# Cross attention: the second and third subtraction of the query split on GpSimd in place of VectorE

## What was changed

The functions that subtract move from VectorE's list to GpSimd's for halves three to eight. On GpSimd the first subtraction (`rest`) stands at the head of iteration i, ahead of the inverse standard deviation and the bias, and the second (`third_part`) at the second group. For half three they stand in the second and third group of iteration 0. `third_part` on GpSimd also waits until VectorE's earlier ones are done. Halves one and two stay on VectorE.

```diff
--- before.py
+++ after.py
@@ -1516,6 +1516,17 @@
                 nc.gpsimd.tensor_tensor(residual[:, n], residual[:, n], o_bias[:, :].rearrange(
                     "p (a d) -> p a d", a=1).broadcast_to([P, NT, D]), ALU.add).then_inc(s["biased"], 1)
 
+            def rest(n):
+                pool.wait_ge(s["p1"], n + 1)
+                nc.gpsimd.tensor_tensor(q[:, n % 2], q[:, n % 2], parts[:, n % 2, 0], ALU.subtract
+                                        ).then_inc(s["rest"], 1)
+
+            def third_part(n):
+                pool.wait_ge(s["p3"], n)
+                pool.wait_ge(s["p2"], n + 1)
+                nc.gpsimd.tensor_tensor(parts[:, n % 2, 2], q[:, n % 2], parts[:, n % 2, 1], ALU.subtract
+                                        ).then_inc(s["p3"], 1)
+
             def first_halves(k):
                 for n, at in ((0, 4), (1, 8), (2, 17)):
                     if k == at:
@@ -1554,15 +1565,22 @@
             for i in range(N + 3):
                 for g in range(NG):
                     if g == 0:
+                        if i >= 1 and half(i + 2):
+                            rest(i + 2)
                         if i >= 1 and half(i + 3):
                             invert_std("f", i + 3)
                         if half(i + 2):
                             bias(i + 2)
                     if g == 1:
+                        if i >= 1 and half(i + 2):
+                            third_part(i + 2)
                         if i == 0:
+                            rest(2)
                             invert_std("f", 3)
                         if i == 0:
                             normalise_f(4)
+                    if g == 2 and i == 0:
+                        third_part(2)
                     if g == 2 and half(i + 5):
                         normalise_f(i + 5)
                     if g == 3:
@@ -1722,8 +1740,6 @@
                         if x == 0 and (m == 0 or m == 4):
                             statistics("f", i + 3)
                         if g == 0 and i >= 1:
-                            if x == 0 and half(i + 2):
-                                rest(i + 2)
                             if half(i + 4):
                                 add_residual("f", i + 4, x)
                         if g == 1:
@@ -1731,13 +1747,7 @@
                                 invert_sums(i - 1)
                             if half(i - 2):
                                 add_residual("g", i - 2, x)
-                            if x == 0 and i >= 1 and half(i + 2):
-                                third_part(i + 2)
-                            if x == 0 and i == 0:
-                                rest(2)
                         if g == 2:
-                            if x == 0 and i == 0:
-                                third_part(2)
                             if x == 1 and half(i - 2):
                                 statistics("g", i - 2)
                         if g == 3:
```

## The computation

```python
def _L0_xattn_ref(x1, x2, Wq, bq, Wk, bk, Wv, bv, Wo, bo):
    ...
    q = x1 @ Wq.T + bq
    k = x2 @ Wk.T + bk
    v = x2 @ Wv.T + bv
    ...
    scores = jnp.einsum('bhnd,bhmd->bhnm', q, k) * scale
    attn = jax.nn.softmax(scores, axis=-1)
    o = jnp.einsum('bhnm,bhmd->bhnd', attn, v)
    o = o.transpose(0, 2, 1, 3).reshape(b, n, DIM)
    return o @ Wo.T + bo
...
x = _layernorm(x + _L0_attn_ref(...), axis=-1)
x = _layernorm(x + _L0_xattn_ref(x, ctx_1024, ...), axis=-1)
x = _layernorm(x + _L0_ffn_ref(x, ...), axis=-1)
```

## Baseline

| | |
|---|---|
| time, median of three runs | 914.63 us |
| time of the profiled execution | 909.7 us |
| its span | 907.6 us |
| TensorE (PE) busy | 803.5 us, 89% |
| VectorE (DVE) busy | 718.6 us, 79% |
| ScalarE (ACT) busy | 575.2 us, 63% |
| GpSimd (POOL) busy | 240.9 us, 27% |

### Profiler output for the unedited kernel

How to read it: one execution, slowest core, us unless ns; L and a number is a source line. 1 busy time by engine, 2 the same in 40 slices (tenths; PEclk the granted TensorE clock), 3 DMA queues, 4 the chain that set the end, 5 groups by cost and what they waited for, 6 DMA issues and landing times. The chain is left out here.

```text
span 907.6 us, 15876 instructions
## 1 busy us (share of the span) xinstructions
PE 803.5 (89%) x5384; PEld 363.3 (40%) x5384; DVE 718.6 (79%) x2018; ACT 575.2 (63%) x736; POOL 240.9 (27%) x285
## 2 busy tenths in 40 slices
PE   7958649999999999999999998889998988868695
PEld 4533213333333333333333342455454544443263
DVE  2869967899999999999999953565788675679797
ACT  2542236776766776676676668465687775549884
POOL 2000012122311222112311144422233321229066
PEclk9977758999999999999999999888899898979799
DMA  7566245221123221222221322787686664212023
GB/s 256 168 194 208 75 121 156 85 92 45 49 86 97 74 72 52 77 69 74 74 73 49 108 69 76 180 209 178 176 202 171 173 163 130 80 71 93 0 82 105
DMA packets 79514, 102.46 MB, mean 113 GB/s; under 512 B 26693, under 2 KB 57802, under 8 KB 76362
## 3 DMA queue, kind: packets, MB, share of 16 engines
q1 hardware_dynamic: 77514, 101.21, 38.0%
q10 hardware_dynamic: 1920, 0.25, 0.2%
HBM read 62.19 MB, written 34.54 MB: 107 GB/s over the span
## 5 line engine op out<-in xcount | busy, mean ns | idle before, releaser
L1329 ACT ACTIVATE tl_probs<-tl_scores_ps 128x1024 f32<-128x1024 f32 (+1 forms) x320 | 283.4, 939 | 148.0 <-PE tl_scores_ps L1085 147.8
L672 DVE CUSTOM_DVE_ANT_0 sa_unused<-sa_mx_ps,sa_mask 128x512 bf16<-128x512 f32 (+3 forms) x512 | 222.5, 485 | 26.8 <-PE sa_mx_ps L650 23.2
L650 PE MATMUL sa_mx_ps<-sa_k_aug,sa_q_aug 96*128 96x512 bf16 (+3 forms) x768 | 217.2, 343 | 23.8 <-DVE sa_part_max L672 11.9
L1085 PE MATMUL tl_scores_ps<-sa_q_aug,sa_k_aug 98*128 98x512 bf16 (+3 forms) x768 | 175.0, 330 | 9.8 <-SPq L855 6.2
L676 DVE TENSOR_REDUCE sa_part_max<-sa_mx_ps 128x1 f32<-128x512 f32 x256 | 164.3, 684 | 16.6 <-PE sa_mx_ps L650 15.8
L1539 POOL TENSOR_SCALAR_AFFINE_SELECT tl_probs<-tl_probs 128x512 f32<-128x512 f32 x128 | 79.6, 634 | 310.6 <-ACT tl_probs L1329 310.4
L1101 PE MATMUL tl_u_ps<-tl_probs,sa_v_aug 128*32 128x512 f32 (+3 forms) x1536 | 157.7, 498 | 1.0 <-POOL tl_probs L1539 0.7
L650 PEld LDWEIGHTS sa_mx_ps<-sa_k_aug,sa_q_aug 96*128 96x128 bf16 x768 | 66.6, 98 | 190.0 <-DVE sa_part_max L672 89.5
L1085 PEld LDWEIGHTS tl_scores_ps<-sa_q_aug,sa_k_aug 98*128 98x128 bf16 x768 | 67.6, 99 | 60.4 <-ACT tl_probs L1329 12.4
L1382 ACT ACTIVATE tl_probs<-tl_scores_ps 77x1024 f32<-77x1024 f32 x64 | 64.9, 1014 | 35.6 <-PE tl_scores_ps L1167 35.6
L1101 PEld LDWEIGHTS tl_u_ps<-tl_probs,sa_v_aug 128*32 128x32 f32 x1536 | 33.6, 108 | 65.6 <-issue 55.9
(11 more groups left out here) (171 smaller groups left out, 1038.8 us busy)
## 6 DMA issues: line engine op xcount, KB each, us to landing
u_self<-tl_u_sb SPq DMA_DIRECT2D x32, 256.0 KB, 2.2
q_parts<-pj_parts SPq DMA_DIRECT2D x8, 768.0 KB, 3.8
sa_q_aug<-q_parts SPq DMA_DIRECT2D x16, 384.0 KB
xq_parts<-tl_parts SPq DMA_DIRECT2D x8, 768.0 KB, 4.4
sa_q_aug<-xq_parts SPq DMA_DIRECT2D x16, 384.0 KB, 5.8
pj_xT<-in_xT SPq DMA_DIRECT2D x8, 512.0 KB, 5.1
sa_q_aug<-q_parts SPq DMA_DIRECT2D x16, 256.0 KB
residual<-in_x SPq DMA_DIRECT2D x8, 512.0 KB, 4.2
```

The source lines that it names most:

```text
L650: mm = pe.matmul(self.mx_ps[:, at_bank % self.NMAX, at:at + w], self.q_aug[0:ROWS, g, h, c * P:(c + 1) * P], self.k_aug[0:ROWS, g, k0:k0 + ...
L672: last = nc.vector.tensor_tensor_reduce(self.unused[:, at_bank % self.NMAX, at:at + w], scores_in, self.mask[:, TH - w:TH], 1.0, -3.0e38, ...
L1085: mm = pe.matmul(scores_ps[:, x, y, at:at + w], k_self[0:ROWS + 2, g, kb * P:(kb + 1) * P], q_self[0:ROWS + 2, g, 2 * x + y, half * TH + q ...
L1329: nc.scalar.activation(probs[:, (g * NU + u) % NBUF, 2 * x:2 * x + 2, 0:w], scores_ps[:, x, :, 0:w], ACT.Exp, scale=QK_SCALE).then_inc(sel ...
```

## A guess before measuring

The prediction took TensorE to set the pace of the cross attention. A loss of 6 us through ScalarE less a gain of 4 us from VectorE made +2 us on 914.6: 917 us, between 908 and 926.

## On the chip

Run time stayed within half a per cent, up by 0.5%.

With the two subtractions on GpSimd (the first, `rest`, and the second, `third_part`; the title's "second and third" are the parts that they lead to) the kernel takes 919.5 us (median of 20 runs, 913.25 to 925.51), against 914.69 us before (20 runs): ratio 1.005, 95% interval 1.0027 to 1.0073. It is slower by half a per cent, 4.8 us. The profiled execution of after has a span of 911.5 us, that of before 907.6 us.

A forecast was written before the change was run, and what follows sets the result against it.

The forecast's parts named there:

- What bounds the stage: Cross attention: TensorE sets the pace, 21.40 of 22 us busy in the stretch shown; it seldom waits for VectorE.
- The loss on ScalarE: Halves five and six: rest on GpSimd ends late, delaying ScalarE's second part; about 3 us lost in each.
- The delay of half six: Half six: GpSimd free at 680.2, rest ends at 682.6, ScalarE's second part starts 3.8 us later.
- the step: ScalarE's late second parts in halves five and six: about 3 us lost each, nothing net in the other four, +6.
- the other named half: Half five: rest ends at about 658.7, ScalarE's second part starts 3.5 us later, about 3 us lost.
- The gain from VectorE: Cross attention: 14.4 us of subtractions leave VectorE; no more than 4 us comes off the end.
- the two terms: Cross attention: +6 us lost through ScalarE's late second parts, -4 us gained from relieving VectorE.
- The length on GpSimd: Subtraction on GpSimd: 2.4 us, the length of the multiplication there, against about 1.2 us on VectorE.

## Afterwards

### Why the prediction was right, and where its sizes were off

The forecast was 917 us, within 908 to 926, and no change beyond 1% as the likeliest case. The measured 919.5 us lies in that range, 0.5% above the time before.

**Main cause of the measured outcome.** The kernel got 4.8 us slower (919.5 against 914.69 us) because of the place of the first subtraction, the rest, in GpSimd's list. It stands there behind the multiplication by the inverted sums, which itself waits for a transfer. ScalarE takes its list in order and stands still ahead of its copy of the second part, which needs the rest, and TensorE runs out of exponentials. In the profiled execution one such wait of 4.19 us cost 3.99 us at the next exponential. With the rest put back on VectorE alone the kernel took 913.78 us (ratio 1.0001); with the rest left on GpSimd but put ahead of that multiplication it took 912.52 us (ratio 0.9969); put further back, behind two more operations, it took 931.07 us (ratio 1.0148). The length of the subtraction on GpSimd and the third part there are not the cause: both were the same or nearly so in the kernel of 912.52 us, whose interval (0.994 to 0.9999) lies apart from the 1.0027 to 1.0073 of the kernel after.

**What bounds the stage** was read rightly: TensorE, and not VectorE. TensorE was 21.40 of 22 us busy in the stretch before and 21.82 in the same stretch after; taking 12.6 us of busy time from VectorE let nothing end earlier by anything like that amount.

**The loss on ScalarE** was forecast as about 3 us in each of halves five and six and nothing net in the others, 6 us in all. The mechanism was the one that the traces show. The delay of half six was worked out as 3.8 us; against the exponential ahead of it, the second part started 3.99 us later than before (5.21 us behind it in place of 1.22). That the two agree so well is partly luck: the multiplication started 1.09 us later against that exponential than the prediction had it, but took 2.35 us and not the 2.92 us of the row read, and the subtraction took 2.12 and not 2.4 us. A further 0.78 us came from the lower clock, which the prediction had not. Half five did not pay in that execution:

```profile
648.54 2.37 POOL L1501 TENSOR_TENSOR sa_k_aug<-sa_k_aug,sa_v_aug 128x1024 f32<-128x1024 f32 x1 [3.75 <-DMA sa_v_aug<-inv_cross]
650.87 2.12 POOL L1521 TENSOR_TENSOR tl_q<-tl_q,tl_parts 128x1024 f32<-128x1024 f32 x1
...
653.30 1.06 ACT L1375 ACTIVATE tl_parts<-tl_q 128x1024 bf16<-128x1024 f32 x1 [0.21 <-issue]
```

The transfer had landed early enough for the multiplication to start at 648.54, ahead of the first part's end at 649.36, and ScalarE came to the second part after the rest was done. In these traces, which half pays goes with when the inverted sums land against the first part. In the execution traced with the third part back on VectorE, ScalarE waited 2.89 us in half six and 2.30 us in half seven. The sum of the step, 6 us, is close to the 7.0 us between the kernel after and the one with the rest ahead (919.5 minus 912.52), so the step held in its mechanism and its size. That two times 3 us came so near was luck in part: in the execution traced, one half lost 4.77 us and the other named half nothing.

**The gain from VectorE** is the mis-sized term. It was put at 4 us, a third of the 12.1 us that TensorE's weight loads waited for the row maxima. By the middle values that was too much. With both subtractions on GpSimd and no wait of ScalarE left, the kernel is 1.7 us under the 914.22 us before by the medians and 2.8 us by the ratio (0.0031 x 914.22), with an interval from 0.1 to 5.5 us, which does not exclude 4 us. The wait that the term was taken from did not fall in the profiled execution: 13.5 us after, 12.1 us before. Another wait for the maxima did: the weight loads of one other matmul (L1158) waited 5.1 us before and 5.2 us with the rest put back on VectorE, but 1.7 to 1.8 us in the four kernels with the rest on GpSimd. So VectorE's relief shows in a wait; that it makes the remaining gain in time is argued and not shown, as that kernel also frees ScalarE of the 2.4 us that it waited for the rest before. By the medians the two terms measured about +7.0 and -1.7 us in place of the forecast +6 and -4 us. Together that is +5.3 and not the measured +4.8 us, since the kernel before took 914.22 us in one set of runs and 914.69 us in the other.

**The length on GpSimd** was taken as 2.4 us from the multiplication with the same element count. It measured 2.12 us, 1.77 times the 1.20 us of VectorE. The Trainium skill, GPSIMD Engine Reference, section Engine selection, says that GpSimd is about twice slower than VectorE for elementwise operations with two inputs. This case's trace agrees roughly, with 1.77.

**Left open.** The kernel with the third part back on VectorE (917.71 us, 0.9975 to 1.0046) does not tell whether the rest on GpSimd, without the third part there, makes the whole loss or only part of it. The profiled execution of after, at 913.25 us, is the fastest of its 20, so the slower ones may have two halves held up; no trace here shows one of them. Why a transfer of `tl_guard` came about 1.1 us later in the iteration that splits half eight is open too.

### What to carry to other kernels

When an operation moves to an idler engine, don't cost it by that engine's busy share but by its place in that engine's list: find what stands in front of it, what that waits for, and who waits behind the moved result. Here the 27% that GpSimd was busy said nothing, while a transfer that let the operation in front start only 3.1 us after the moved operation's own input was ready (676.50 against 673.37) made most of the loss in the profiled execution. Put a short operation on whose result a busy engine waits ahead of one that waits for a transfer, if its own input comes first: the same two subtractions gave 912.52 us in that order and 919.5 us in the other.

### What the runs showed of the hardware

In half six a short idle time of TensorE cost more than itself. TensorE was busy 3.22 of the 4 us from 678 to 682 us, and then had no matmul for 2.52 us. The granted clock was 1.00 from 678 to 682 us, and 0.50, the level of 1.2 GHz, from 686 to 689 us, where it was 1.00, the level of 2.4 GHz, before the change. The first row is of after, the second of before:

```profile
686.00:689.00 3.00, 3.00 (x8) 2.22 (x8) 0.61 (x2) 2.25 (x4) 0.56 (x1) 0.50 0.52 180
686.00:689.00 3.00, 2.72 (x27) 1.49 (x28) 1.44 (x4) 1.83 (x4) 0.00 (x0) 1.00 0.74 262
```

Eight matmuls (L1123) took 3.63 us in place of 1.97 us. Of those 1.66 us, 0.78 us showed in the exponentials that followed.

VectorE's rest was not always 1.2 us in the kernel before. In half seven it took 2.57 us:

```profile
699.50 2.34 POOL L1501 TENSOR_TENSOR tl_probs<-tl_probs,sa_v_aug 128x1024 f32<-128x1024 f32 x1 [5.26 <-DMA sa_v_aug<-inv_cross]
...
700.36 2.57 DVE L1638 TENSOR_TENSOR tl_q<-tl_q,tl_parts 128x1024 f32<-128x1024 f32 x1
```

It started at 700.36 while GpSimd's multiplication ran until 701.84; 701.84 plus 1.20 is 703.04, and it ended at 702.93, as if it had waited for that multiplication. In half six it was the other way round: VectorE's rest began first, at 676.78, and GpSimd's multiplication, begun at 677.29, took 2.92 us where it took 2.35 us after the change. The twelve subtractions together took 18.3 us on VectorE in that execution, not the 14.4 us of twelve times 1.2. On GpSimd the six rests took 2118 to 2125 ns. The Trainium skill, SBUF — State Buffer, section "SBUF: two separate sides", says that VectorE with two inputs in SBUF and GpSimd take a shared pair of ports as an exclusive lock, and that the one that starts first has it for its whole instruction while the other blocks. The trace agrees, with the 2.57 us of VectorE where GpSimd was first and the 2.92 us of GpSimd where VectorE was.
